# A transformer block on one core: all fc2 tiles move between the query-major scores, and the softmax maxima are turned to rows in two parts

### What does this kernel compute?

```python
B, N, C, H, HD = 4, 1024, 512, 16, 32      # MLP = 2048
mod = silu(c) @ ada_w.T + ada_b            # six shifts, scales and gates
h = modulate(layernorm(x), shift_msa, scale_msa)
q, k, v = qkv(h)                           # 16 heads of 32
attn = where(mask, q @ k.T * HD ** -0.5, -1e9)
attn = softmax(attn) @ v
x = x + gate_msa * (attn @ proj_w.T + proj_b)
h = modulate(layernorm(x), shift_mlp, scale_mlp)
x = x + gate_mlp * (gelu(h @ fc1_w.T + fc1_b) @ fc2_w.T + fc2_b)
```

### What was edited?

All eight fc2 tiles become fillers among the query-major scores. The maxima of heads 0 to 2 are split after score 23, transposed after score 26 and loaded as rows; those of head 3 follow at key-major position 2, the denominators at position 6. The key-major order now begins with the early heads. A key tile's weighing comes in one block (it was two halves), the first after eight key-major scores. The spread of the denominators moves from position 7 to 12, the projections from 9, 13, 17, 21 to 14, 18, 22, 26. The transposed tiles join the rotation through the three `pair` buffers.

```diff
-FC2_INSIDE = 4
-WEIGH_AFTER = (1, 3)
-SPREAD_AT = 7
-PROJ_AT = (9, 13, 17, 21)
+EARLY = HG - 1
+EARLY_TILES = EARLY * TT
+TURN0_AFTER = 26
+TURN1_AT = 2
+TURN2_AT = 6
+SPREAD_AT = 12
+PROJ_AT = (14, 18, 22, 26)
+KEY_ORDER = [(0, 0), (0, 1), (0, 2), (1, 0), (1, 1), (0, 3), (1, 2), (1, 3)] + [(kt, h) for kt in range(2, TT) for h in range(HG)]
...
-    units = [("fc2", 0), ("v", 0), ("fc2", 1), ("v", 1)] + [("fc2", tt) for tt in range(2, FC2_INSIDE)]
+    units = [("fc2", 0), ("v", 0), ("fc2", 1), ("v", 1)] + [("fc2", tt) for tt in range(2, TT)]
...
+def weighed_after(j):
+
+    kt, h = KEY_ORDER[j]
+    if kt == 1:
+        return 0 if h == HG - 1 else None
+    return kt - 1 if kt >= 2 and h == 2 else None
...
+                for late, heads in ((0, slice(0, EARLY)), (1, slice(EARLY, HG))):
+                    sp.wait_ge(stat_t_ready, 3 * n + late + 1)
+                    sp.dma_start(q_st[MAX_ROW:MAX_ROW + 2, heads, :].bitcast(F32).rearrange("r h (t j) -> r (h t) j", j=P),
+                                 max_rows[turns[late][2], :]).then_inc(rows_loaded[late], 16)
...
+                    if t == EARLY_TILES - 1:
+                        max_split(0, 0, EARLY_TILES)
+                    if t == TURN0_AFTER + 1:
+                        turned_out(0)
+                max_split(1, EARLY_TILES, TILES)
+                turned_out(1)
...
-                if m is not None:
-                    for tt in range(FC2_INSIDE, TT - 2):
-                        fc2(m, tt)
-                pe.wait_ge(stat_ready, n + 1)
-                nc.tensor.transpose(pair[2][:, 0:P], stat[:, :], ident[:, :]).then_inc(stat_turned, 1)
-                if m is not None:
-                    fc2(m, TT - 2)
-                    fc2(m, TT - 1)
-                pe.wait_ge(rows_loaded, 16 * (n + 1))
-                pe.wait_ge(stat_t_ready, n + 1)
...
+                    elif what == "turn":
+                        pe.wait_ge(stat_ready, 3 * n + i + 1)
+                        nc.tensor.transpose(dst[:, 0:P], turns[i][0][:, :], ident[:, :]).then_inc(stat_turned, 1)
+                    elif what == "key":
+                        kt, h = KEY_ORDER[i]
+                        if i == 0:
+                            pe.wait_ge(rows_loaded[0], 16 * (n + 1))
+                        if kt == 0 and h == EARLY:
+                            pe.wait_ge(rows_loaded[1], 16 * (n + 1))
```

More of the change, by code:

```diff
@@ L83, in fc2_half, with query_units, key_units, keys_through @@
     return 0 if tt < 2 else tt % 2
-def key_major_units(with_proj):
+def query_units():
     units = []
     for t in range(TILES):
-        if t == SPREAD_AT:
+        units.append(("score", t))
+        if t == TURN0_AFTER:
+            units.append(("turn", 0))
+    return units
+def key_units(with_proj):
+    units = []
+    for j in range(TILES):
+        if j == TURN1_AT:
+            units.append(("turn", 1))
+        if j == TURN2_AT:
+            units.append(("turn", 2))
+        if j == SPREAD_AT:
             units.append(("spread", 0))
-        if with_proj and t in PROJ_AT:
-            units.append(("proj", PROJ_AT.index(t)))
-        units.append(("score", t))
-    return units
+        if with_proj and j in PROJ_AT:
+            units.append(("proj", PROJ_AT.index(j)))
+        units.append(("key", j))
+    return units
+def weighed_after(j):
[3 more added lines that the diff above has]
+    return kt - 1 if kt >= 2 and h == 2 else None
+def keys_through(kt):
+    return 1 + max(j for j, (k, h) in enumerate(KEY_ORDER) if k == kt)
 def block_kernel(nc, x, cond_t, mask, wqkv, wproj, wfc1, wfc2, proj_b, fc2_b, ada_wt, ada_bt, ada_bg, out):
@@ L136, in block_kernel @@
         inv_den = sb("inv_den", [P, TILES])
-        stat = sb("stat", [P, 4 * TILES])
-        stat_t = sb("stat_t", [4 * TILES, P])
+        max_cols = sb("max_cols", [P, P])
+        den_cols = sb("den_cols", [P, P])
+        max_rows = sb("max_rows", [P, P])
+        den_rows = sb("den_rows", [2 * TILES, P])
         mod_all = sb("mod_all", [P, B, NMOD])
@@ L238, in block_kernel @@
         exp_done = sem("exp_done")
+        stat_primed = sem("stat_primed")
         stat_step = sem("stat_step")
@@ L242, in block_kernel @@
         stat_t_ready = sem("stat_t_ready")
-        rows_loaded = sem("rows_loaded")
+        rows_loaded = [sem("early_rows_loaded"), sem("late_rows_loaded")]
         den_loaded = sem("den_loaded")
@@ L288, in place @@
             return pair[units.index((what, i)) % 3]
+        late_row = P // 2
+        turns = ((max_cols, max_rows, slice(0, 2 * EARLY_TILES)), (max_cols, max_rows, slice(late_row, late_row + 2 * (TILES - EARLY_TILES))),
+                 (den_cols, den_rows, slice(0, 2 * TILES)))
         def at(dram, i):
@@ L400, in step @@
                     sp.dma_start(x_next[:, :, :], row_block(x, 1)).then_inc(x_loaded, 16)
-                sp.wait_ge(stat_t_ready, n + 1)
-                sp.dma_start(q_st[MAX_ROW:MAX_ROW + 2, :, :].bitcast(F32).rearrange("r h (t j) -> r (h t) j", j=P),
-                             stat_t[0:2 * TILES, :]).then_inc(rows_loaded, 16)
+                for late, heads in ((0, slice(0, EARLY)), (1, slice(EARLY, HG))):
+                    sp.wait_ge(stat_t_ready, 3 * n + late + 1)
+                    sp.dma_start(q_st[MAX_ROW:MAX_ROW + 2, heads, :].bitcast(F32).rearrange("r h (t j) -> r (h t) j", j=P),
+                                 max_rows[turns[late][2], :]).then_inc(rows_loaded[late], 16)
+                sp.wait_ge(stat_t_ready, 3 * n + 3)
                 sp.dma_start(den_row[:, :].bitcast(F32).rearrange("h (t j) -> h t j", j=P),
-                             stat_t[2 * TILES:4 * TILES, :]).then_inc(den_loaded, 16)
+                             den_rows[:, :]).then_inc(den_loaded, 16)
                 if ln2 is not None:
@@ L626, in step @@
                     act.wait_ge(u_ready, JT * HALVES * (m + 1))
+                units = query_units() + key_units(not known(g, 0))
                 for t in range(TILES):
@@ L630, in step @@
                             v_out(n + 1, half)
+                    dst = place(units, "score", t)
                     act.wait_ge(neg_max_ready, TILES * n + t + 1)
-                    nc.scalar.activation(pair[t % 3][:, :], pair[t % 3][:, :], ACT.Exp, bias=neg_max[:, t:t + 1],
+                    nc.scalar.activation(dst[:, :], dst[:, :], ACT.Exp, bias=neg_max[:, t:t + 1],
                                          accum_out=den[:, t:t + 1]).then_inc(exp_done, 1)
@@ L635, in step @@
                     act.wait_ge(fc2_full, TT * (m + 1))
[L637 to L640, removed]
+                for j, (kt, h) in enumerate(KEY_ORDER):
+                    act.wait_ge(score_t_full, TILES * n + j + 1)
                     if kt >= 2 and h == 0:
                         act.wait_ge(probs_used, HALVES * (TT * n + kt - 1))
-                    nc.scalar.activation(probs[:, (kt % 2) * HG + h, :], place(units, "score", t)[:, :], ACT.Exp).then_inc(exp_done, 1)
+                    nc.scalar.activation(probs[:, (kt % 2) * HG + h, :], place(units, "key", j)[:, :], ACT.Exp).then_inc(exp_done, 1)
             loops(act, step)
@@ L663, in _ @@
             nc.vector.memset(k_st[STACK:STACK + 3, :, :].bitcast(F32), 1.0).then_inc(stacks_primed, 1)
+            nc.vector.memset(max_cols[:, :], 0.0).then_inc(stat_primed, 1)
+            nc.vector.memset(den_cols[:, :], 0.0).then_inc(stat_primed, 1)
+            dve.wait_ge(stat_primed, 2)
             dve.wait_ge(silu_exp, 1)
@@ L861, in step, with max_split, turned_out @@
                 due = fillers(m is not None)[1]
+                units = query_units() + key_units(not known(g, 0))
+                def max_split(i, first, end):
+                    base = turns[i][2].start
+                    high, low = slice(base, base + end - first), slice(base + end - first, base + 2 * (end - first))
+                    dve.wait_ge(neg_max_ready, TILES * n + end)
+                    nc.vector.tensor_copy(max_cols[:, high].bitcast(F32R), neg_max[:, first:end]).then_inc(stat_step, 1)
+                    dve.wait_ge(stat_step, 4 * n + i + 1)
+                    nc.vector.tensor_tensor(max_cols[:, low], neg_max[:, first:end], max_cols[:, high], ALU.subtract).then_inc(stat_ready, 1)
+                def turned_out(i):
+                    _, rows, which = turns[i]
+                    dve.wait_ge(stat_turned, 3 * n + i + 1)
+                    nc.vector.tensor_copy(rows[which, :], place(units, "turn", i)[which, 0:P]).then_inc(stat_t_ready, 1)
                 for t in range(TILES):
@@ L866, in step @@
                     dve.wait_ge(score_full, TILES * n + t + 1)
-                    nc.vector.tensor_reduce(neg_max[:, t:t + 1], pair[t % 3][:, :], AX_X, ALU.max,
+                    nc.vector.tensor_reduce(neg_max[:, t:t + 1], place(units, "score", t)[:, :], AX_X, ALU.max,
                                             negate=True).then_inc(neg_max_ready, 1)
[L870 to L873, removed]
```

(78 more changed lines are left out.)

### Where does the old version spend its time?

One profiled execution on the slowest core, in us unless ns is written; L12 is line 12 of the kernel. 1 busy time (PEld: TensorE's weight loads), 2 busy tenths in 40 slices (PEclk: granted clock), 3 DMA queues, 4 the chain that ended last, 5 costly groups with the idle time before them and its releaser, 6 DMA issues.

```text
span 2463.4 us, 25529 instructions
## 1 busy us (share of the span) xinstructions
PE 2183.1 (89%) x8768; PEld 1279.7 (52%) x8768; DVE 1270.8 (52%) x1714; ACT 1404.9 (57%) x1979; POOL 464.5 (19%) x331
## 2 busy tenths in 40 slices
PE   7787878788999999997999999897999999995999
PEld 4433333336465555635555464644646464653777
DVE  4616254567354453746627273758717263566334
ACT  3657575756656474764747475664757566464211
POOL 1000000023030402115030121204112030402542
PEclk9897988889999999998999999998999999997999
DMA  8311202124130303146130301334221030413111
GB/s 243 97 33 34 69 1 70 40 73 102 36 99 6 98 1 88 57 117 150 53 82 19 86 18 42 102 106 134 44 54 46 11 93 5 137 47 88 52 45 40
DMA packets 60081, 167.33 MB, mean 68 GB/s; under 512 B 8392, under 2 KB 10952, under 8 KB 55120
## 3 DMA queue, kind: packets, MB, share of 16 engines
q1 hardware_dynamic: 59984, 166.08, 25.0%
HBM read 99.97 MB, written 14.70 MB: 47 GB/s over the span
## 4 chain that ended last, share of the span: by engine, by line
PE 59%; issue 13%; DVE 11%; ACT 9%; POOL 4%; DMA 3%; SPq 1%; ACTq 0%; DVEq 0%; POOLq 0%
PE tail L1020 12%; PE pair L1189 9%; PE tail L1164 9%; PE tail L985 6%; PE pair L1069 6%; PE pair L1144 5%; ACT pair L632 4%; DVE neg_max L867 4%; PE pair L1046 4%; PE pair L985 4%; ACT probs L643 3%; PE tail L1013 2%; DVE x_next L751 2%; POOL u_lo L478 2%; DMA w_proj<-in_wproj 1%
## 5 line engine op out<-in xcount | busy, mean ns | idle before, releaser
L643 ACT ACTIVATE probs<-pair 128x1024 f32<-128x1024 f32 x512 | 499.8, 1025 | 266.6 <-PE pair L1189 263.5
L867 DVE TENSOR_REDUCE neg_max<-pair 128x1 f32<-128x1024 f32 x512 | 598.6, 1217 | 72.4 <-PE pair L1144 69.8
L632 ACT ACTIVATE pair<-pair,neg_max 128x1024 f32<-128x1024 f32 x512 | 557.4, 1089 | 76.6 <-DVE neg_max L867 74.5
L1144 PE MATMUL pair<-k_st,q_st 97*128 97x512 f32 x1024 | 397.2, 484 | 80.8 <-ACT pair L632 60.4
L470 POOL TENSOR_TENSOR w_lo<-w_raw,w_hi 128x512 fp32r<-128x512 f32 x112 | 148.1, 1354 | 1238.0 <-DVE fc_bias L780 1234.4
L1189 PE MATMUL pair<-q_st,k_st 99*128 99x512 f32 x1024 | 346.5, 451 | 31.9 <-DMA q_st<-stat_t 14.1
L1144 PEld LDWEIGHTS pair<-k_st,q_st 97*128 97x128 f32 x1024 | 189.9, 206 | 263.1 <-ACT pair L632 197.4
L1189 PEld LDWEIGHTS pair<-q_st,k_st 99*128 99x128 f32 x1024 | 176.1, 193 | 276.2 <-ACT probs L643 147.6
L1164 PE MATMUL tail<-probs,v_tok 128*32 128x512 f32 x2048 | 269.6, 604 | 11.7 <-ACT probs L643 11.7
L1069 PE MATMUL pair<-h,w_qkv 128*128 128x512 f32 x512 | 225.4, 598 | 2.8 <-issue 2.8
L786 DVE CAST u_hi<-u_full 128x512 fp32r<-128x512 f32 x128 | 100.3, 803 | 234.8 <-ACT u_full L563 214.4
(11 more groups left out here) (111 smaller groups left out, 2431.8 us busy)
## 6 DMA issues: line engine op xcount, KB each, us to landing
w_raw<-in_wfc SPq DMA_DIRECT2D x16, 1026.0 KB, 4.9
x_next<-in_x SPq DMA_DIRECT2D x8, 2048.0 KB, 8.4
q_st<-q_hi SPq DMA_DIRECT2D x128, 128.0 KB, 4.7
k_st<-k_hi SPq DMA_DIRECT2D x128, 128.0 KB, 2.9
w_raw<-in_wfc SPq DMA_DIRECT2D x16, 1024.0 KB, 5.5
w_qkv<-in_wqkv SPq DMA_DIRECT2D x17, 769.5 KB, 4.5
attn_acc<-in_proj_b SPq DMA_DIRECT2D x4, 2048.0 KB, 15.2
mlp_acc<-in_fc_b SPq DMA_DIRECT2D x4, 2048.0 KB, 22.5
```

The costliest lines, as they stand in the source:

```text
L632: nc.scalar.activation(pair[t % 3][:, :], pair[t % 3][:, :], ACT.Exp, bias=neg_max[:, t:t + 1], accum_out=den[:, t:t + 1]).then_inc(exp_do ...
L643: nc.scalar.activation(probs[:, (kt % 2) * HG + h, :], place(units, "score", t)[:, :], ACT.Exp).then_inc(exp_done, 1)
L867: nc.vector.tensor_reduce(neg_max[:, t:t + 1], pair[t % 3][:, :], AX_X, ALU.max, negate=True).then_inc(neg_max_ready, 1)
L1144: last = nc.tensor.matmul(pair[t % 3][:, half * N:(half + 1) * N], q_st[0:MAX_ROW, h, qt * P:(qt + 1) * P], k_st[0:MAX_ROW, h, half * N:(h ...
```

### What were the times without the change?

| | |
|---|---|
| median of 3 executions | 2466.57 us (2464.44 to 2471.5) |
| span of the profiled execution (its own time) | 2463.4 us |
| TensorE matmuls busy | 2183.1 us (89%) |
| TensorE weight loads | 1279.7 us (52%) |
| VectorE | 1270.8 us (52%) |
| ScalarE | 1404.9 us (57%) |
| GpSimd | 464.5 us (19%) |
| chain that ended last | TensorE 59%, issue 13%, VectorE 11%, ScalarE 9% |

### Faster or slower?

Slower: a run takes 2.5% more time than it did.

The median is 2530.79 us (2527.45 to 2534.77) against 2469.03 us for the kernel before, timed beside it: ratio 1.0251, 95% interval 1.0233 to 1.0268. The forecast was 2469 us.

What follows compares the result with a forecast made beforehand. TensorE was taken to bound the twelve fc2 steps, latency at the turn the four without fc2. About 18 us lost in the twelve and 16 us saved in the four gave +2 us: 2469 us, range 2446 to 2488.

Steps and rivals of the forecast that it cites:

- The sum: Whole kernel: about 18 us lost in twelve fc2 steps, 16 us saved in four without fc2, +2 us, 2469 us.
- the price of the uncovered turn: After the last score of the twelve fc2 steps: 1.5 us lost per step, about 18 us in twelve.
- The fillers gain 1 us per step among the query-major scores: In fc2 steps, up to the last score: four moved tiles fill idle time, less some losses; 1 us gained.
- TensorE's wait for GpSimd's low weights in tile 0: Query-major scores of fc2 steps: third piece of tile 0 comes at score 3, not 5; some 2 us lost.
- 2.6 + 0.85 us: Idle time in the twelve fc2 steps that the four moved fc2 tiles can fill at most.
- After the last score nothing covers the latency: Turn of fc2 steps: maximum, exponential, eight key-major exponentials precede the first weighing; TensorE idles some 4 us, before 1.4 us.
- The four steps without fc2 gain 4 us each: Turn of these steps: ScalarE's 6.1 us idle goes, about 2 us is given back; about 16 us saved in four.
- the two more scores before the first weighing: Steps without fc2: eight score tiles instead of six precede the first weighing, giving about 2 us back.
- The strongest way to the other side: Fillers close nearly all query-major idle time, key phase starts 3 us earlier, fc2 steps lose nothing: 2446 us.

### Why was the prediction wrong?

The main cause is that the change made the key-major part of the steps longer by more than it saved among the query-major scores. In the twelve steps with fc2 the query-major part, fc2 included, became 40.5 us shorter in sum (653.0 to 612.5 us) and the key-major part 82.1 us longer (501.4 to 583.5 us). Of these 82.1 us, 46.6 are longer busy time of TensorE, whose clock stood at the 1.2 GHz level for 109.2 us in these parts, where before it never did; 15.9 are idle time at the turn, ahead of the first weighing; 19.6 are idle time behind it, beside the undivided weighing. Another 20 us came from w_proj landing late in three steps. The whole went from 2469.0 to 2530.8 us.

The sum had been +18 us in the twelve steps and -16 us in the four without fc2. It came out as +41.6, +2.0 and, from w_proj, which it did not have, +20.4 us. The step that failed first is the price of the uncovered turn: idle time alone, at an unchanged clock.

- *The fillers gain 1 us per step among the query-major scores.* The kind was right and the size too small: 40.5 us in twelve steps, 3.4 us each, although TensorE's wait for GpSimd's low weights in tile 0 grew as forecast (in one step from 0.64 to 2.46 us). I had taken 2.6 + 0.85 us as all the idle time that could be filled, from a window that left out the first 7.8 us of the part; in the whole of it TensorE was idle 6.1 us in that step. Over the twelve steps 17.2 of the 40.5 us are idle time (67.0 to 49.8 us) and 23.3 shorter busy time, whose reason stays open.
- *After the last score nothing covers the latency, and TensorE idles 4 us where it idled 1.4.* The idle time was right in number: 43.8 us long and 39.69 busy, so 4.1 us, in the key-major part of a step without projections. In part that was luck: in the twelve steps only half of the idle time stands at the turn (25.5 us); the other half comes from the first weighing on (26.4 us, before 6.8), where I had expected no change. Here the sum failed: I took the idle time as the whole loss, some 2.6 us. That step's part grew by 7.2 us (36.6 to 43.8), and the twelve by 6.8 us each, of which 3.9 are longer busy time.
- *Missing: the clock.* In one step TensorE was busy 2.49 of the first 4.40 us of the key-major part, with gaps of 0.17 to 1.07 us; then its granted clock stood at 0.50 (the 1.2 GHz level) for 10.2 us, and a weighing of 1.92 us took 3.64. Before, the clock was 1.00 in all of these twelve parts; in the four steps without fc2, whose turn nothing covers, it was already at the low level for 17.8 us in sum, a sign that I did not read. With twenty matmuls that compute nothing of use put into those gaps, the low clock vanished from the twelve parts (109.2 to 0 us) and the kernel took 2510.35 us, 20.4 us less, although TensorE had more to do. That shows that the clock is a cause; 20.4 us is what filling the gaps gives back, not the whole price. The Trainium skill, "TensorE: Matmul & The Clock Gate", section "A second HAM failure mode: psum-queue depth-cycling", describes a bf16 kernel in which TensorE stands still briefly and often while it cycles through PSUM buffers, and so swings between its two clock levels. By that rule, removing the short gaps should give time back; the trace agrees, with no time left at the low level in the twelve parts and 20.4 us less in all.
- *Missing: the undivided weighing.* I read its later first place but not its cost as a block. Cut into halves again, with all else as changed, the kernel took 2514.37 us, 16.4 us less; TensorE's idle time from the first weighing on fell from 26.4 to 6.8 us in the twelve steps, what it had been before the change.
- *Missing: the way from the spread to w_proj.* With the spread of the denominators at position 12, VectorE's residual additions in the steps that finish a batch came later, and with them the output store, the load of x queued behind it and that of w_proj; in one of these steps the last projections waited 6.52 us for w_proj, before 0.19. With the additions put ahead of the spread this wait was gone and the kernel took 2512.45 us, 18.3 us less. I had followed the compute engines and not the DMA queue.
- *The four steps without fc2 gain 4 us each.* They lost 2.0 us in all. The 6.1 us that ScalarE stood at the turn did go, and the query-major part up to the first key-major matmul shrank by 5.1 us (48.7 to 43.6 on average); the key-major part gave it back (42.4 to 48.0). I counted the two more scores before the first weighing, but neither clock (17.8 to 44.0 us at the low level in the four parts) nor block.
- *The strongest way to the other side.* I had put it at 2446 us, with fillers that close nearly all idle time. They closed a quarter of it, 17.2 of 67.0 us, and the loss behind them was larger.

Moving the four fc2 tiles was not by itself the loss, as long as the rest of the change stays. With them put back at the turn and all else as changed, the kernel took 2534.07 us: the key-major parts gave back 39.8 us and the query-major parts took 47.7 us more. With the four tiles put back, the weighing in halves and the residual additions ahead of the spread, all three in one kernel, it took 2479.68 us, so 51.1 of 61.8 us are accounted for by these three together. They are not separate terms: alone they bring -3.3, 16.4 and 18.3 us, which is 31.4 and not 51.1. In company with the other two the tiles may thus be worth some 16 us (an estimate, 51.1 less 16.4 and 18.3); the two without the tiles were not run. And the filled gaps and the residual additions gain 20.4 and 18.3 us alone, and 31.4 us together. The last 11 us belong to the turn in two parts, the new order of the first keys and the later spread and projections; which of these, stays open. The trace of that kernel points to the turn: TensorE is idle 11.0 us more than before ahead of the first weighing, in twelve steps, and 0.9 us more behind it.

### What carries over to other kernels?

When filler work is moved away from a point where the pipeline turns round, price what follows the point as well: TensorE then runs in short bursts there, and the matmuls behind it may run at half clock. Here, with the rest of the change in place, the move came out about even: 47.7 us gained among the query-major scores, 39.8 us lost behind the turn. The weighing in one block and the late residual additions cost 16.4 and 18.3 us by themselves. A few matmuls without use, put where it waits, are a cheap test of whether the clock is the cost. And when a step is moved later in an engine's order, follow what that engine does behind it out to the DMA queue: three steps that finish a batch paid 20 us for a copy that had moved by five positions.

### What did the runs show of the hardware?

I had not expected the clock to fall where no single gap exceeded 1.07 us and TensorE had been busy 2.49 of the 4.40 us before. Nor that twenty useless matmuls in those gaps (232 instead of 212 TensorE matmuls recorded in the key-major part of one step) would make that part shorter, 47.90 instead of 50.90 us.
